# Two passes over the tokens: gate and up for pairs of tiles, then down and mix

### Which function is being tuned?

```python
def lora_add(base, inp, A, B):
    Ab = A[layer_idx][lora_indices]
    Bb = B[layer_idx][lora_indices]
    t = jnp.einsum('bri,bni->bnr', Ab, inp)
    return base + jnp.einsum('bor,bnr->bno', Bb, t) * SCALE
gate = lora_add(jnp.einsum('bnh,fh->bnf', x, W_gate), x, A_gate, B_gate)
up = lora_add(jnp.einsum('bnh,fh->bnf', x, W_up), x, A_up, B_up)
act = jax.nn.silu(gate) * up
down = lora_add(jnp.einsum('bnf,hf->bnh', act, W_down), act, A_down, B_down)
...
x = x + down
x = x + jnp.einsum('bct,bcd->bdt', x, weights[condition])
```

### What does the change do?

The kernel makes two passes. In the first, 16 steps take two tiles each: every slice of F is computed for both tiles, gate and up, in four of eight banks, while the other four are read; the turned product goes to memory for all 32 tiles and stays there. The slices are now 384, 512 and 480 columns wide (the first has 128 columns of A beside it for one group of each tile, 512 in all). B is gathered in three parts, one for each slice and tile. In the second pass each tile's turned product is read back, split into the space that held part of the gate and up weights, and multiplied; the gathers of A-down, B-down and the mix rows now belong to this pass. The down weights are loaded during the second pair instead of at the head. Raw data of the second pass lie where raw data of the first lay. The diff, cut to its core (mostly the added side):

```diff
+        def at_part(w, tile, b):
+            return w[:, tile.parity, b, 0:4 * P].rearrange("p (c n) -> p c n", n=P)
+        banks = [[ctx.enter_context(nc.psum_tensor(f"ps{s}{n}", [P, 512], F32)) for n in range(4)] for s in range(2)]
+        d_banks = (banks[1][0:2], banks[1][2:4])
+        mix_ps = banks[0][0]
...
+    slices = (range(0, 3), range(3, 7), range(7, FC))
...
+        def bank(p, q, i, g, head):
+            s = (1, 0, 1)[q] if head else (p.parity + q + 1) % 2
+            return banks[s][2 * i + g]
...
+        raw = sb("raw", [P, 8 * 512])
+        xt_raw = raw[:, 0:2 * H].rearrange("p (i n) -> p i n", i=2)
+        a_raw = raw[:, 2 * H:2 * H + 2 * SAMPLES * AGU].rearrange("p (i s n) -> p i s n", i=2, s=SAMPLES)
+        b_raw = raw[:, 4 * 512:].rearrange("p (i n) -> p i n", i=2)
...
+        later = b_gu[:].rearrange("p i n -> p (i n)")
+        h_hi, h_lo, b_dn = (later[:, H * n:H * (n + 1)] for n in range(3))
+        at_raw = (raw[:, 0:QUADS * TURNED], act_sb[:].rearrange("p s n -> p (s n)")[:, 0:QUADS * TURNED])
+        at = QUADS * TURNED
+        a_dn_raw = [raw[:, at + SAMPLES * AD * n:at + SAMPLES * AD * (n + 1)].rearrange("p (s n) -> p s n", s=SAMPLES)
+                    for n in range(2)]
+        at += 2 * SAMPLES * AD
+        xr = [raw[:, at + H * n:at + H * (n + 1)] for n in range(2)]
+        assert at + 2 * H <= 8 * 512
+        b_dn_raw = [blocks[:, n].rearrange("p k c j -> p (k c j)") for n in range(2)]
...
+            def put(p, q, i, order=ORDER):
+                j = order[q]
+                at = sp.snap(p.times(2, i))
+                sp.wait_ge(turned, event(p, q, i))
+                n = len(slices[j])
+                sp.dma_start(turned_out[bass.ds(at, 1), :, :, Q * slices[j].start:Q * slices[j].stop]
+                             .rearrange("a p k m -> (a p) k m"),
+                             blocks[:, i, :, 0:n, :].rearrange("p k c j -> p k (c j)")
+                             ).then_inc(put_done[i], 16)
+            def pair_step(p):
+                for i in range(2):
+                    put(p - 1, 2, i)
+                load_xt(p + 1)
+                for q in range(2):
+                    for i in range(2):
+                        put(p, q, i)
...
+            def get(tile, first=False):
                 at = sp.snap(tile.times(1))
                 if not first:
+                    sp.wait_ge(at_done, tile.times(NS, -NS))
+                for k in range(QUADS):
+                    sp.dma_start(at_raw[tile.parity][Q * k:Q * (k + 1), :].rearrange("i (q m) -> i q m", q=QUADS),
+                                 turned_out[bass.ds(at, 1), :, k, :].rearrange("a (q i) m -> i (a q) m", q=QUADS)
+                                 ).then_inc(at_ld[tile.parity], 16)
...
+            def load_b(p, i, j):
+                nth = 2 * (HEAD if p == 0 else ORDER).index(j) + i
+                if EVENTS * p + nth >= 2:
+                    pool.wait_ge(b_split, EVENTS * p + nth - 1)
+                gather(b_raw[:, i, 0:2 * widths[j]], b_all[j], row[:, 2 * p + i, SAMPLES:SAMPLES + 1], b_ld[i])
+            def load_a_down(t):
+                if t == 0:
+                    pool.wait_ge(b_split, ALL)
                 if t >= 2:
                     pool.wait_ge(ad_done, t - 1)
                 for s in range(SAMPLES):
+                    gather(a_dn_raw[t % 2][:, s, :], ad_all, row[:, t, s:s + 1], ad_ld[t % 2])
             def load_b_down(t):
+                if t == 0:
+                    for i in range(2):
+                        pool.wait_ge(put_done[i], 16 * NS * PAIRS)
                 if t >= 2:
                     pool.wait_ge(bd_done, t - 1)
+                gather(b_dn_raw[t % 2], bd_all, row[:, t, SAMPLES:SAMPLES + 1], bd_ld[t % 2])
             def load_mix(t):
                 gather(mix_in[:], w_mix, row[:, t, SAMPLES + 1:], mix_ld)
@@ -430,67 +476,173 @@
...
+                for i in range(2):
+                    load_b(0, i, j)
+            for p in range(1, PAIRS):
+                for i in range(2):
+                    load_a(p, i)
+                for j in ORDER:
+                    for i in range(2):
+                        load_b(p, i, j)
             load_mix(0)
             set_mix(0)
+            for t in range(2):
+                load_a_down(t)
+            for t in range(2):
+                load_b_down(t)
             for t in range(1, TILES):
+                if 2 <= t + 1 < TILES:
+                    load_a_down(t + 1)
                 load_mix(t)
                 set_mix(t)
...
+            def pair_step(p, more=True, second=False):
+                for i in range(2):
+                    silu(p - 1, 2, i, head=second)
+                for i in range(2):
+                    t_t(p, i, i)
+                for i in range(2):
+                    b(p, i, 1, second=second)
+                if second:
+                    down_weights(0, 4)
+                for i in range(2):
+                    silu(p, 0, i)
+                if second:
+                    down_weights(4, 8)
+                elif more:
+                    xt(p + 1)
+                for i in range(2):
+                    b(p, i, 2, second=second)
+                if second:
+                    down_weights(8, FC)
+                for i in range(2):
+                    silu(p, 1, i)
+                if second:
+                    xt(p + 1)
+                if more:
+                    for i in range(2):
+                        a_gu(p + 1, i)
+                    for i in range(2):
+                        b(p + 1, i, 0)
...
+            def tile_step(tile, more=True, second=False, first=False):
+                if not first:
+                    td_t(tile - 1, first=second)
+                if more:
+                    a_down(tile + 1, first=first)
+                    act_t(tile + 1, 0, first=first)
+                if not first:
+                    h_part(tile - 1, first=second)
+                if more:
+                    act_t(tile + 1, 1, first=first)
+                    act_t(tile + 1, 2, first=first)
+                b_down(tile, first=first)
+                mix(tile, first=first)
+            t0 = Step(0, 0)
...
+            def tile_step(tile, more=True, first=False, second=False):
+                if not first:
+                    td_chain(tile - 1, first=second)
+                    td_t(tile - 1)
+                if more:
+                    a_down(tile + 1)
+                    act_t(tile + 1, 0)
+                if not first:
+                    h_sum(tile - 1)
+                    h_part(tile - 1)
+                if more:
+                    act_t(tile + 1, 1)
+                    act_t(tile + 1, 2)
+                b_down(tile)
+                if not first:
+                    out_sum(tile - 1)
+                mix(tile)
...
+            def dense(p, q, i, g):
+                if q == 0 and i == g:
+                    if i == 0:
+                        pe.wait_ge(xt_done, p.times(1, 1))
+                    pe.wait_ge(agu_done[i], p.times(1, 1))
+                pe.wait_ge(mul_done if g else silu_done, event(p, q - 2, i))
+                group(p, q, i, g, range(HC))
+            def adapt(p, q, i, head=False):
+                j = (HEAD if head else ORDER)[q]
+                pe.wait_ge(tt_split, p.times(2, (2 - i if head else i + 1)))
+                pe.wait_ge(b_split, event(p, q, i))
+                for g in range(2):
+                    ps = bank(p, q, i, g, head)[:, f_cols(j)]
+                    rows = b_part(i, j)[:, widths[j] * g:widths[j] * (g + 1)]
+                    nc.tensor.matmul(ps, tt_hi[:, i, g, :], rows, start=False, stop=False, skip_group_check=(j == 0 and i == g))
+                    nc.tensor.matmul(ps, tt_lo[:, i, g, :], rows, start=False, stop=True,
+                                     skip_group_check=(j == 0 and i == g)
+                                     ).then_inc(up_mm if g else gate_mm, 1)
+            def pair_step(p):
+                for q in range(NS):
+                    for i, g in ((0, 0), (1, 1), (0, 1), (1, 0)):
+                        dense(p, q, i, g)
+                    for i in range(2):
+                        adapt(p, q, i)
...
+            def down(tile, b, first=False):
                 pe.wait_ge(at_done, tile.times(NS, b + 1))
                 if b == 0:
                     pe.wait_ge(ad_done, tile.times(1, 1))
+                    if first:
+                        pe.wait_ge(mul_done, ALL - 2)
+                        pe.wait_ge(wd_done, FC)
                     else:
...
+            def tile_step(tile, second=False):
+                down(tile, 0, first=second and tile.offset == 1 and False)
+                adapt_down(tile - 1)
+                down(tile, 1)
+                mix(tile - 1, first=second)
+                down(tile, 2)
+            t0 = Step(0, 0)
+            for n in range(NS):
+                down(t0, n, first=True)
+            pe.wait_ge(at_done, 2 * NS)
```

(274 more changed lines are left out.)

937 lines of the change are left out of this document (358 added, 579 removed).

### What did one profiled run look like?

One profiled execution on the slowest core, in us unless ns is written; L12 is line 12 of the kernel. 1 busy time (PEld: TensorE's weight loads), 2 busy tenths in 40 slices (PEclk: granted clock), 3 DMA queues, 4 the chain that ended last, 5 costly groups with the idle time before them and its releaser, 6 DMA issues.

```text
span 940.8 us, 14686 instructions
## 1 busy us (share of the span) xinstructions
PE 917.8 (98%) x5066; PEld 830.3 (88%) x5066; DVE 526.3 (56%) x911; ACT 331.3 (35%) x581; POOL 268.1 (28%) x360
## 2 busy tenths in 40 slices
PE   7869999999999999999999999999999999999998
PEld 6768889998999998999998999999999999999997
DVE  5863646556645556645546645546645546655544
ACT  5642333323333323433333433333433333432321
POOL 5352323133323133323123323223323223323200
PEclk8999999999999999999999999999999999999999
DMA  9745534455444455444455445456444455445412
GB/s 353 246 146 164 159 124 152 158 183 185 116 173 154 155 182 193 122 159 156 155 180 193 128 153 160 152 178 193 131 154 160 153 175 193 139 145 165 145 61 73
DMA packets 111472, 152.06 MB, mean 162 GB/s; under 512 B 44800, under 2 KB 79744, under 8 KB 107360
## 3 DMA queue, kind: packets, MB, share of 16 engines
q1 hardware_dynamic: 97120, 77.93, 25.8%
q0 software_dynamic: 14336, 73.94, 23.8%
HBM read 121.34 MB, written 30.47 MB: 161 GB/s over the span
## 4 chain that ended last, share of the span: by engine, by line
PE 91%; DMA 4%; DVE 2%; POOL 1%; issue 1%; ACT 1%; SPq 0%; DVEq 0%; ACTq 0%; POOLq 0%
PE d_banks L960 28%; PE gu_ps L908 17%; PE gu_ps L905 17%; PE gu_ps L906 17%; PE gu_ps L920 4%; PE gu_ps L922 4%; DMA stage<-turned 2%; DMA b_raw<-in_b_all,row 1%; PE d_banks L973 1%; PE d_banks L975 1%; PE mix_ps L986 1%; PE mix_ps L985 1%; PE mix_ps L987 1%; DMA turned<-stage 1%; DMA a_raw<-in_a_all,row 1%
## 5 line engine op out<-in xcount | busy, mean ns | idle before, releaser
L905 PE MATMUL gu_ps<-wgu_hi,xt_hi 128*128 128x480 f32 x756 | 288.7, 382 | 4.0 <-DVE wgu_lo L636 3.9
L908 PE MATMUL gu_ps<-wgu_hi,xt_lo 128*128 128x480 f32 x756 | 289.6, 383 | 0.0
L906 PE MATMUL gu_ps<-wgu_lo,xt_hi 128*128 128x480 f32 x756 | 288.4, 382 | 0.0
L393 POOL DMA_INDIRECT a_raw<-in_a_all,row x128 | 138.4, 1082 | 232.9 <-DVE wd_lo L636 199.2
L905 PEld LDWEIGHTS gu_ps<-wgu_hi,xt_hi 128*128 128x128 f32 x756 | 143.1, 189 | 26.4 <-DVE wgu_lo L636 4.8
L906 PEld LDWEIGHTS gu_ps<-wgu_lo,xt_hi 128*128 128x128 f32 x756 | 143.0, 189 | 22.4
L908 PEld LDWEIGHTS gu_ps<-wgu_hi,xt_lo 128*128 128x128 f32 x756 | 143.0, 189 | 22.4
L960 PE MATMUL d_banks<-wd_hi,at_hi 128*128 128x256 f32 (+2 forms) x704 | 152.4, 297 | 3.2 <-DVE at_lo L636 3.2
L960 PE MATMUL d_banks<-wd_hi,at_lo 128*128 128x256 f32 (+2 forms) x704 | 152.1, 297 | 0.0
L960 PE MATMUL d_banks<-wd_lo,at_hi 128*128 128x256 f32 (+2 forms) x704 | 152.0, 297 | 0.0
L511 ACT ACTIVATE act_sb<-gu_ps 128x480 f32<-128x480 f32 (+1 forms) x95 | 52.6, 554 | 279.0 <-PE gu_ps L922 279.0
(11 more groups left out here) (98 smaller groups left out, 916.5 us busy)
## 6 DMA issues: line engine op xcount, KB each, us to landing
turned<-stage SPq DMA_DIRECT2D x61, 256.0 KB, 2.9
stage<-turned SPq DMA_DIRECT2D x244, 64.0 KB, 2.1
xt_raw<-in_x_cols SPq DMA_DIRECT2D x32, 256.0 KB, 6.9
xr<-in_x_rows SPq DMA_DIRECT2D x32, 256.0 KB, 3.1
out<-xr SPq DMA_DIRECT2D x32, 256.0 KB, 6.7
turned<-stage SPq DMA_DIRECT2D x31, 192.0 KB, 2.4
stage<-turned SPq DMA_DIRECT2D x124, 48.0 KB, 1.9
a_raw<-in_a_all,row POOLq DMA_INDIRECT x128, 3.5
```

The costliest lines, as they stand in the source:

```text
L393: return nc.gpsimd.indirect_dma_start(to, None, rows, bass.IndirectOffsetOnAxis(at, 0)).then_inc(sem, 16)
L905: nc.tensor.matmul(ps, xt_hi[:, p, c, :], w_hi, start=(c == 0), stop=False)
L906: nc.tensor.matmul(ps, xt_hi[:, p, c, :], w_lo, start=False, stop=False)
L908: last = nc.tensor.matmul(ps, xt_lo[:, p, c, :], w_hi, start=False, stop=(j == 0 and c == HC - 1))
```

### How long did it take before?

| what | value |
|---|---|
| time, median of 3 | 940.9 us |
| the profiled execution's own time, and its span | 942.61 us, 940.8 us |
| TensorE (PE) busy | 917.8 us, 98% |
| VectorE (DVE) busy | 526.3 us, 56% |
| ScalarE (ACT) busy | 331.3 us, 35% |
| GpSimd (POOL) busy | 268.1 us, 28% |
| TensorE share of the chain that ended last | 91% |
| mean granted TensorE clock | 0.989 |
| moved between memory and the core | 152 MB, mean 162 GB/s |
| GpSimd's time for one gather of A, mean over 200 to 800 us | 1.08 us |
| one gather of A, issue to landing, median over 200 to 800 us | 3.4 us (over the whole span 3.5) |
| one gather of B (gate and up), the same | 7.0 us |
| the gather of the mix rows, the same | 5.8 us |
| GpSimd waiting for the mix rows in 200 to 800 us | 108.7 us in 22 waits |
| TensorE idle in 0 to 100 us, 100 to 200 us, 200 to 920 us | 16.8 us, 2.1 us, 0.0 us |

### What was expected?

TensorE was to bound the first pass, GpSimd the second. Head 22 us plus 581 ends near 603; filling 9, tiles 354 and tail 18 add 381: 984 us, with the lower clock 988, range 950 to 1020.

### Did it help?

New time over old: 1.106, so slower.

The kernel after takes 1040.9 us, the median of 4 runs (1035.3 to 1045.2), against 941.25 us for the kernel before (4 runs beside it, 939.9 to 942.1). The ratio is 1.106, with a 95% interval of 1.101 to 1.112: slower by 10.6%. The profiled execution has a span of 1040.7 us at a mean granted TensorE clock of 0.96 (before 0.989).

What follows compares the result with a forecast made beforehand.

Steps and rivals of the forecast that it cites:

- No TensorE work goes away: Whole kernel: matmuls and columns per tile stay the same, so TensorE needs 36.3 us a pair, then 9.9 us a tile.
- GpSimd becomes the bound of the second pass: Second pass: GpSimd's gathers, landing wait and copies, 11.8 us a tile, exceed TensorE's 9.9 us and set the pace.
- GpSimd's chain takes 11.8 us a tile: Second pass, per tile: A-down gathers 5.5 us, mix gather 1.25, landing wait 2.7, copies 1.0, B-down 1.4.
- the wait for the mix rows: Second pass, GpSimd's chain: landing estimated at 2.7 us a tile behind small gathers, against 5.2 us before.
- The head: Start of the first pass: about 22 us over the work; two tiles per weight piece win perhaps 10 us.
- The start of the second pass: Between the passes: filling the second pass was to take 9 us.
- The way to a faster kernel (932 us): Second pass: GpSimd stays within 9.9 us a tile, TensorE stays the bound, about 932 us; chance of faster 0.15.
- TensorE's lower clock: After TensorE's gaps: a little extra time for its lower clock, raising the sum from 984 to 988 us.

### Why was the prediction right on the direction and too low on the time?

The prediction was 988 us, with a range of 950 to 1020. Measured were 1040.9 us: a loss of 100 us where 47 had been forecast.

**What sets the time after the change.** The main cause is GpSimd's serial chain in the second pass: four gathers of A-down 5.4 us, the gather of the mix rows 1.2, the wait until they land 3.7, four copies 0.9 and the gather of B-down 1.7 take 13.0 us a tile by the trace, where TensorE needs 9.9 us. In the kernel before, the same chain had the 28 us of a whole tile, and GpSimd waited 287 of 600 us for VectorE. With the four copies given to VectorE and the mix rows gathered into two buffers in turn, so that GpSimd waits for no landing, the kernel took 949.2 us instead of 1040.9, and TensorE ran 9.9 us a tile without a wait. With the order of ScalarE's and VectorE's work changed alone it stayed at 1041.2 us.

**No TensorE work goes away: right.** In the first pass the kernel after runs 36.25 us a pair of tiles, against 36.3 forecast. With the copies moved to VectorE, the second pass ran the forecast 9.9 us a tile.

**GpSimd becomes the bound of the second pass: right.** TensorE idles 73 us there between 620 and 1030 us, and GpSimd waits for no other engine.

**GpSimd's chain takes 11.8 us a tile: this step failed.** It takes 13.0 by its parts and 13.17 by the chain of waits, from the first product of tile 1 to the last of tile 31: (1031.07 - 622.92) / 31. Over 31 tiles that is 42 us of the 53 us by which 988 missed 1040.9; the head and the start of the second pass, below, are 11 more. The term that was mis-sized is the wait for the mix rows: forecast 2.7 us, measured 3.7, about 31 us of the 42. It was taken from how fast a gather of A lands in the kernel before, 3.5 us after its issue. The mix rows of the second pass land 4.7 us after theirs. More traffic on the whole is not the reason: the kernel before moved 162 GB/s in its steady stretch, this pass 142. What differs is what the gather meets. It is the sixth in a row, and the read-back of the turned product is issued just ahead of it in most tiles. With one of the four gathers of A-down left out, which also put the read-back 1.5 to 2.0 us behind it, the wait fell to 1.5 us and the kernel took 954.6 us; with one of four reads of the turned product, to 2.4 us and 1007.1 us. In the one tile where the kernel after issued the read-back 1.9 us behind the gather, with all gathers in place, the rows landed after 3.1 us. How the 4.7 us divide between the two is an estimate: about 1.6 us for the read-back, about 0.8 us for the longer row. A further 0.3 us of the chain is at B-down, a gap of 0.53 us ahead of it and a longer gather, 1.7 us against 1.4.

**The head: about 22 us over the work of the first pass; the first pass to end near 603 us.** It ends at 609.6 us, 7 us later, 29 us over the 581 us of work. The trace shows TensorE waiting at 20 to 50 us for gathers of B and for the split of weights, its granted clock 0.67 from 30 to 50 us:

```profile
30.00:40.00 10.00, 7.51 (x23) 6.35 (x22) 6.04 (x13) 4.51 (x9) 4.09 (x5) 0.67 0.62 194
40.00:50.00 10.00, 6.70 (x21) 5.54 (x20) 6.52 (x11) 5.41 (x10) 7.11 (x7) 0.67 0.57 194
```

B, the second of the two adapter matrices of gate and up, comes in six gathers there, each from the third on freed by a split two before it. The chain of waits goes through two of them:

```profile
20.30 6.25 DMA raw<-in_b_all,row
26.57 1.07 ACT b_gu L508
27.66 1.29 DVE b_gu L727
...
29.50 5.26 DMA raw<-in_b_all,row
```

So two tiles to a weight piece fill TensorE at 10 to 20 us, but the head does not become shorter by the 10 us that were hoped for: TensorE idles 13.4 of the first 100 us, against 16.8 in the kernel before, at the same mean clock of 0.91. The better head is argued from the trace alone; no run isolates it.

**The start of the second pass: 9 us until it is filled.** The first tile's down product takes 8.7 us of these, and the second tile's cannot start before the last product of the first pass has been turned out of the buffer that its read-back goes to. The trace has 13.3 us from 609.6 to 622.9, the read-back alone 5.16 (start us, us, what):

```profile
609.67 0.58 ACT act_sb L557
...
615.26 5.16 DMA act_sb<-turned
...
622.92 4.89 PE ps L1048 x24
```

**The way to a faster kernel (932 us), with GpSimd under 9.9 us a tile,** is what moving the copies to VectorE gave: TensorE was the bound as that path said, but the time was 949.2 us, still 1.1% over the kernel before (0.6 to 1.7%). What is above TensorE's work of 32 x 28.0 us is about 45 us of the span before and 52 of the 947.8 us with the copies moved: there the first pass ends 32 us over its work, the start of the second pass waits some 7 us, and the mix and store of the last tile follow. Two passes have two starts.

**TensorE's lower clock, taken as 4 us: it took far more of TensorE's time, and no cost to the kernel could be seen.** After a wait of 4.09 us 42 matmuls of the down product took 6.82 us, and after one of 1.10 us 5.62. From 620 to 1030 us TensorE was busy for 337.5 us with 2257 matmuls, which at 9.9 us for 73 are 306 us: the lower clock took about 31 us. They stand in time that TensorE would else have idled, as GpSimd waited for no other engine; that they cost the kernel nothing is argued from this and was not tested.

### What carries over to other kernels?

When work is split into passes, add up each engine's serial chain per tile for each pass, waits for landing included: an engine that is busy for 28% of a span can be the bound of the pass that gets all its work. Rows that an engine gathers and must then copy put a wait for their landing into its chain; here a second buffer, with the copies on another engine, took it out. Take a landing time from a gather in the same place: with as many gathers just ahead of it and the same transfers issued beside it. The mean traffic did not foretell it: 4.7 us at 142 GB/s, 2.3 us at 177 GB/s with one gather left out.

### What did the runs show of the hardware that was not expected?

- One gather fewer in a row of six saved about 3 us a tile (13.4 to 10.2 us over 640 to 840 us), though it costs GpSimd 1.35 us. The mix rows, 16 KB, land after 2.3 us with it left out and after 4.7 with all six; the read-back was issued behind them in the one case and mostly ahead of them in the other, so the gather is not the only difference. By the Trainium skill, DMA: Bandwidth & Descriptors, section on the anatomy of one DMA on the gpsimd path, a transfer takes about 2.0 us plus its bytes at 436 GB/s. The 2.3 us agree with that, the 4.7 us are twice it.
- With only a quarter of the read-back on SyncE's queue, the rows of GpSimd's queue landed after 3.1 us in place of 4.7. By the same page of the Trainium skill, section on queues, rings and completion order, each transfer engine takes turns between the queues that have work for it. The run agrees so far as one queue's load delayed the other's.
- A gather shows 0.94 us on GpSimd's line and lands after 4.7 us. The Trainium skill, Perfetto Trace Analysis, section on the DMA instruction of GpSimd, says that the profile's end of such an instruction is the end of writing descriptors and not of the data's movement. The trace agrees in that the rows land 3.8 us after that end.
- After the wait of 4.09 us TensorE's granted clock was at its lower level of 1.2 GHz from 807 to 810 us (0.53, 0.50 and 0.50 in three rows of 1 us) and, after TensorE had been busy throughout these, back at 2.4 GHz from 811 us:

```profile
807.00:808.00 1.00, 1.00 (x5) 0.79 (x4) 1.00 (x3) 0.24 (x2) 0.92 (x1) 0.53 0.52 74
808.00:809.00 1.00, 1.00 (x6) 1.00 (x5) 1.00 (x3) 0.27 (x1) 0.70 (x2) 0.50 0.47 188
809.00:810.00 1.00, 1.00 (x6) 1.00 (x5) 0.05 (x1) 0.00 (x0) 0.69 (x2) 0.50 0.40 129
...
811.00:812.00 1.00, 1.00 (x10) 1.00 (x9) 0.45 (x2) 0.00 (x0) 0.79 (x1) 1.00 0.42 116
```
